# A fused attention-and-expert block: one-hot operands in PSUM, halved low parts, and new loads and orders

## What was changed

- A position is computed into spare columns of the PSUM bank that TensorE filled with the ranks. The one-hots read it there, and the bank is kept until the last of them. The base of each expert is added by a matmul.
- The one-hots and `packed` are laid out as pairs of tokens; `packed` is made in two operations instead of one.
- Each low part is made in two operations of half the size.
- `gap`, two small operations, moves from VectorE to GpSimd.
- Batch 0's x is loaded in 4 pieces and its w1 in 2; the router's weights are loaded from ScalarE's queue, and the zeroed pad row is stored after batch 0's loads.
- The orders of all five engines and the places of the fillers are new (two excerpts shown).

```diff
...
-    "smooth w2 2, low 16, smooth w1 3, low 17, low 18, low 19, residual 2, low 20, low 21, low 22, low 23, gather 0, "
-    "gate times up 3, gather 1, root 2 3, gather 2, deviation 2 2, gather 3, gather 4, smooth w2 3, gather 5, "
...
+    "low 18, smooth w2 2, low 19, deviation 2 1, gap 0, low 20, low 21, low 22, low 23, gate times up 3, gather 0, "
+    "residual 2, gather 1, gather 2, gather 3, root 2 3, deviation 2 2, smooth w2 3, gather 4, gather 5, gather 6, "
...
-    "a scales 2, smooth x 3, w2 scales 2, x scales 3, choose 0, w1 scales 3, product 2 2, place 0, list 0, table 0, "
-    "w2 columns 3, indices 0, product 1 3, moments 2 2, a columns 3, smoothing 2 3, x low 0, smooth a 3, x low 1, "
...
+    "moments 2 1, smoothing 2 2, smooth a 2, a scales 2, w2 scales 2, choose 0, product 1 3, place 0, list 0, "
+    "table 0, indices 0, product 2 2, w2 columns 3, x low 0, a columns 3, moments 2 2, smoothing 2 3, up 0, x low 1, "
...
-    ("w1 columns", 0): 14, ("rows 1", 0): 6, ("w1 scale row", 0): 14, ("rows 2 inverse", 0): 16,
-    ("a transposed", 1): 6, ("place", 0): 13, ("sort step", 0): 3, ("sort step", 1): 8, ("sort step", 2): 16,
-    ("sort step", 3): 4,
+    ("w1 columns", 0): 14, ("x columns", 0): 4, ("rows 1", 0): 5, ("w1 scale row", 0): 20, ("rows 1", 1): 4,
+    ("rows 2 inverse", 0): 5, ("w1 transposed", 1): 15, ("a transposed", 0): 6, ("product 2", 0): 4, ("rows 1", 3): 3,
+    ("sort step", 0): 5, ("sort step", 1): 4, ("sort step", 2): 4, ("sort step", 3): 4,
...
+        share = sb("share", [P, P], F32)
...
-        slot = sb("slot", [P, 2, J * E], F32)
         slots = sb("slots", [P, 2, K, J * E], F32)
-        pos = sb("pos", [P, 2, K, J], F32)
-        rounding = sb("rounding", [P, 2, K, J], F32)
-        place_of = sb("place_of", [P, 2, 2, K, J], F16)
-        onehot = sb("onehot", [P, K, 2, P, J], F16)
-        packed = sb("packed", [P, 3, P, J], F16)
+        place_of = sb("place_of", [P, 2, K, J], F32)
+        onehot = sb("onehot", [P, K, 2, J // 2, P, 2], F16)
+        packed = sb("packed", [P, 3, J // 2, P, 2], F16)
...
-            sp.dma_start(rw[:], router_w.rearrange("(c p) e -> p c e", p=P)).then_inc(sem("router_in"), 16)
-
             def load_x(b):
                 if b > 0:
                     sp.wait_ge(sem("xn_ready"), upto(b - 1, J))
-                sp.dma_start(x_in[:], x_dram[b]).then_inc(sem("x_in"), 16)
+                    sp.dma_start(x_in[:], x_dram[b]).then_inc(sem("x_in"), 16)
+                else:
+                    for j in range(J):
+                        sp.dma_start(x_in[:, j], x_dram[b][:, j]).then_inc(sem(f"x_piece{j}"), 16)
 
             def load_w1(b):
                 if b > 0:
                     ring_q.done(sp, "w1 transposed", C - 1, b - 1)
-                sp.dma_start(w1_in[:, :, 0:D], w1_dram[b]).then_inc(sem("w1_in"), 16)
+                    sp.dma_start(w1_in[:, :, 0:D], w1_dram[b]).then_inc(sem("w1_in"), 16)
...
+                    for n in range(2):
+                        half = slice(n * D // 2, (n + 1) * D // 2)
+                        sp.dma_start(w1_in[:, :, half], w1_dram[b][:, :, half]).then_inc(sem(f"w1_half{n}"), 16)
...
-            sp.wait_ge(sem("zeroed"), 1)
-            sp.dma_start(tokens_dram[N:N + P], blank).then_inc(sem("pad_stored"), 16)
...
-                pool.tensor_tensor(lo, staged(k), hi, ALU.subtract).then_inc(sem("lo_done"), 1)
+                for n in range(2):
+                    c = slice(n * hi.shape[1] // 2, (n + 1) * hi.shape[1] // 2)
+                    pool.tensor_tensor(lo[:, c], staged(k)[:, c], hi[:, c], ALU.subtract).then_inc(sem("lo_done"), 1)
...
+            def gap_of(g):
+
+                m = len(GROUPS[g])
+                first = GROUPS[g][0] % 2
+                pool.wait_ge(sem("mask_ready"), g + 1)
+                pool.tensor_tensor(gap[:, 0:m], best[:, 0, 0:m], best[:, 1, 0:m], ALU.subtract).then_inc(sem("gap_made"), 1)
+                pool.wait_ge(sem("gap_made"), g + 1)
+                pool.wait_ge(sem("shift1"), GROUPS[g][-1] + 1)
+                pool.tensor_tensor(gap[:, 0:m], gap[:, 0:m], rstd[:, first:first + m, 1], ALU.mult).then_inc(sem("gap_ready"), 1)
...
-            def moments(which, src, ready, per_batch, b):
+            def moments(which, src, b):
 
                 st, m = stats[:, b % 2, which], mv[:, b % 2, which]
                 for j in range(J):
-                    if j < per_batch:
-                        dve.wait_ge(ready, upto(b, per_batch, j) * (16 if per_batch == 1 else 1))
+                    if which == 0 and b == 0:
+                        dve.wait_ge(sem(f"x_piece{j}"), 16)
+                    elif which == 0 and j == 0:
+                        dve.wait_ge(sem("x_in"), 16 * b)
+                    elif which == 1:
+                        dve.wait_ge(sem("x1_ready"), upto(b, J, j))
...
-                dve.wait_ge(sem("shift1"), GROUPS[g][-1] + 1)
-                then(dve.tensor_tensor(gap[:, 0:m], best[:, 0, 0:m], best[:, 1, 0:m], ALU.subtract))
-                first = GROUPS[g][0] % 2
-                dve.tensor_tensor(gap[:, 0:m], gap[:, 0:m], rstd[:, first:first + m, 1], ALU.mult).then_inc(sem("gap_ready"), 1)
                 rank = ring_x.empty(dve, "place", 0, g)
                 if g > 0:
                     ring_x.emptied(dve, "place", 0, g - 1)
-                then(dve.tensor_tensor(slot[:, 0:m].rearrange("p m (j e) -> p (m j) e", e=E),
-                                       rank[:, 0:m * J * E].rearrange("p (t e) -> p t e", e=E),
-                                       spread(base[g][:], [P, m * J, E], 1), ALU.add))
-                dve.tensor_tensor(base[g + 1][:], rank[:, m * J * E:(m * J + 1) * E], base[g][:], ALU.add).then_inc(ring_x.taken, 1)
+                dve.tensor_copy(base[g + 1][:], rank[:, m * J * E:(m * J + 1) * E]).then_inc(sem("base_ready"), 1)
                 then(dve.tensor_tensor(slots[:, 0:m], chosen[:, 0:m].rearrange("p m k j e -> p m k (j e)"),
-                                       spread(slot[:, 0:m], [P, m, K, J * E], 2), ALU.mult))
-                then(dve.tensor_reduce(pos[:, 0:m], slots[:, 0:m].rearrange("p m k (j e) -> p m k j e", e=E), AX.X, ALU.add))
-
-                then(dve.tensor_scalar(rounding[:, 0:m], pos[:, 0:m], 1.0 / P, 0.5 / P - 0.5, ALU.mult, ALU.add))
-                then(dve.tensor_scalar(place_of[:, 1, 0:m], rounding[:, 0:m], ROUND, ROUND, ALU.add, ALU.subtract))
-                then(dve.scalar_tensor_tensor(out=place_of[:, 0, 0:m], in0=place_of[:, 1, 0:m], scalar=-float(P), in1=pos[:, 0:m],
+                                       spread(rank[:, 0:m * J * E].rearrange("p (m x) -> p m x", m=m), [P, m, K, J * E], 2), ALU.mult))
+                spare = rank[:, 2 * P:2 * P + 4 * m * K * J].rearrange("p (s m k j) -> p s m k j", s=4, m=m, k=K)
+                place_at, pos, rounding = spare[:, 0:2], spare[:, 2], spare[:, 3]
+                then(dve.tensor_reduce(pos, slots[:, 0:m].rearrange("p m k (j e) -> p m k j e", e=E), AX.X, ALU.add))
+
+                then(dve.tensor_scalar(rounding, pos, 1.0 / P, 0.5 / P - 0.5, ALU.mult, ALU.add))
+                then(dve.tensor_scalar(place_of[:, 0:m], rounding, ROUND, ROUND, ALU.add, ALU.subtract))
+                then(dve.tensor_scalar(place_at[:, 1], rounding, ROUND, ROUND, ALU.add, ALU.subtract))
+                then(dve.scalar_tensor_tensor(out=place_at[:, 0], in0=place_of[:, 0:m], scalar=-float(P), in1=pos,
                                               op0=ALU.mult, op1=ALU.add))
 
                 for n, b in enumerate(GROUPS[g]):
...
 
                             after_sort(step - K)
                         for s in range(2):
-                            then(dve.tensor_tensor(onehot[:, k, s], number[:], spread(place_of[:, s, n, k], [P, P, J], 1), ALU.is_equal))
+                            ins = dve.tensor_tensor(onehot[:, k, s], spread(number[:, :, 0:2], [P, J // 2, P, 2], 1),
+                                                    spread(place_at[:, s, n, k].rearrange("p (h i) -> p h i", i=2), [P, J // 2, P, 2], 2),
+                                                    ALU.is_equal)
+                            if n == m - 1 and k == K - 1 and s == 1:
+                                ins.then_inc(ring_x.taken, 1)
+                                ring_x.emptied(dve, "place", 0, g)
+                            else:
+                                then(ins)
                         if n == 0 and k == 0:
                             batches = slice(GROUPS[g][0], GROUPS[g][-1] + 1)
                             dve.wait_ge(sem("weighed"), g + 1)
                             then(dve.tensor_tensor(values[:, 2, batches], weight[:, 0:m], values[:, 1, batches], ALU.subtract))
                         if step > 0:
                             after_sort(step - 1)
-                        dve.tensor_tensor(packed[:], spread(onehot[:, k, 0], [P, 3, P, J], 1), spread(values[:, :, b, k], [P, 3, P, J], 2),
```

(87 more changed lines are left out.)

## The computation

```python
# layer 1, per batch; w1 is (512, 512), w2 is (512, 256)
def smooth_quant_linear(x, w):
    s = max(sqrt(max(amax(|x|, 0), EPS) / max(amax(|w|, 0), EPS)), EPS)
    xs, ws = x / s, w * s
    x_scale = max(amax(|xs|, -1), EPS) / 127;  w_scale = max(amax(|ws|, -1), EPS) / 127
    x_q, w_q = clip(round(xs / x_scale)), clip(round(ws / w_scale))
    return x_q @ w_q.T * x_scale * w_scale.T
gate, up = split(smooth_quant_linear(layernorm(x), w1))
x1 = x + smooth_quant_linear(silu(gate) * up, w2)
# layer 2; 8 experts, D = 512, F = 256
xn2 = layernorm(x1)
weights, experts = top_k(softmax(xn2 @ router_w), 2)      # weights scaled to sum to 1
out = x1 + sum over the 2 experts of weight * ((silu(xn2 @ gate[e]) * (xn2 @ up[e])) @ down[e])
```

## Baseline

| What | Value |
|---|---|
| Time, median of 3 runs | 412.88 us (410.58 to 438.5) |
| Profiled execution | 408.86 us, span 406.9 us |
| Busy of span: PE / DVE / ACT / POOL | 84% / 57% / 51% / 60% |
| PE busy in 0 to 50, 50 to 100, 100 to 150, 150 to 175 us | 34.9, 35.6, 43.7, 19.2 us |
| DVE busy in the same stretches | 29.3, 42.3, 43.4, 22.8 us |
| PE busy in 250 to 300, 300 to 350 us | 49.0, 49.8 us |
| Low part of a gate or up matrix, line 567, POOL | 16 operations, 2172 ns each |
| One-hots (line 842) on the chain of waits | 2.2% of the span |
| GpSimd's wait for the first list of gather indices (line 913) | 10.3 us, once |

### Profiler output for the unedited kernel

How to read it: one execution, slowest core, us unless ns; L and a number is a source line. 1 busy time by engine, 2 the same in 40 slices (tenths; PEclk the granted TensorE clock), 3 DMA queues, 4 the chain that set the end, 5 groups by cost and what they waited for, 6 DMA issues and landing times.

```text
span 406.9 us, 6243 instructions
## 1 busy us (share of the span) xinstructions
PE 343.2 (84%) x1860; PEld 204.4 (50%) x1860; DVE 233.6 (57%) x512; ACT 206.3 (51%) x386; POOL 244.3 (60%) x264
## 2 busy tenths in 40 slices
PE   5767867876987886889989988999999999999960
PEld 3435425564656753467545634555555555545420
DVE  1675888799698999875855674333333333333310
ACT  1439669968776657151942545344444343434330
POOL 5374896999577965266237314546667666666340
PEclk9898989998699599895999999999999999999995
DMA  6840934739546562203471373655876567766552
GB/s 207 278 163 16 345 156 146 268 102 363 155 157 217 197 207 67 89 26 87 103 226 27 53 234 105 120 107 88 151 123 118 98 111 131 116 138 108 82 70 26
DMA packets 26590, 56.77 MB, mean 140 GB/s; under 512 B 2560, under 2 KB 12800, under 8 KB 24512
## 3 DMA queue, kind: packets, MB, share of 16 engines
q0 software_dynamic: 8736, 20.45, 27.9%
q1 hardware_dynamic: 17824, 35.93, 25.3%
HBM read 37.50 MB, written 18.87 MB: 139 GB/s over the span
## 4 chain that ended last, share of the span: by engine, by line
PE 48%; DVE 24%; POOL 8%; issue 7%; ACT 6%; DMA 4%; POOLq 0%; DVEq 0%; SPq 0%; ACTq 0%
PE bank_h L1255 19%; PE bank_q L1276 9%; DVE rmax L725 5%; PE bank_q L1127 4%; PE bank_t L1240 3%; DVE amax L695 3%; PE bank_t L1127 3%; PE bank_q L1178 2%; DVE xn L737 2%; DVE onehot L842 2%; PE bank_r L1212 2%; PE bank_h L1155 2%; DMA w_in<-tokens,gather_at 2%; PE bank_r L1266 1%; DVE packed L849 1%
## 5 line engine op out<-in xcount | busy, mean ns | idle before, releaser
L1255 PE MATMUL bank_h<-gu_hi,xT 128*128 x312 | 104.6, 381 | 1.4 <-DVE xT L928 1.2
L1255 PE MATMUL bank_h<-gu_lo,xT 128*128 x156 | 59.6, 382 | 0.0
L928 DVE SCALAR_TENSOR_TENSOR xT<-bank_t,xT 128x512 f16<-128x512 f32 x39 | 26.8, 690 | 53.9 <-ACT xT L1056 53.7
L1276 PE MATMUL bank_q<-dn_hi,aT 128*128 x156 | 52.8, 379 | 2.3 <-DVE aT L946 2.0
L1255 PEld LDWEIGHTS bank_h<-gu_hi,xT 128*128 128x128 f16 x312 | 30.7, 98 | 31.4 <-issue 3.0
L639 POOL DMA_INDIRECT w_in<-tokens,gather_at x30 | 29.9, 997 | 20.4 <-DVE gather_at L913 10.3
L567 POOL TENSOR_TENSOR gu_lo<-stage,gu_hi 128x1024 bf16<-128x1024 f32 x16 | 34.6, 2172 | 12.2 <-ACT gu_hi L1013 12.1
L936 DVE SCALAR_TENSOR_TENSOR gated<-bank_h,gated 128x256 f32<-128x256 f32 x39 | 16.5, 423 | 33.1 <-ACT gated L1063 33.1
L695 DVE TENSOR_REDUCE amax<-bank_t 128x1 f32<-128x512 f32 x48 | 31.0, 684 | 6.7 <-PE bank_t L1127 6.6
L660 POOL DMA_INDIRECT out<-h,scatter_at x17 | 26.9, 1584 | 13.0 <-DMA out<-h,scatter_at 4.7
L1063 ACT ACTIVATE gated<-bank_h 128x256 f32<-128x256 f32 x39 | 15.0, 384 | 37.3 <-PE bank_h L1255 37.3
(11 more groups left out here) (192 smaller groups left out, 741.0 us busy)
## 6 DMA issues: line engine op xcount, KB each, us to landing
x_in<-in_x SPq DMA_DIRECT2D x4, 1024.0 KB, 5.2
w_in<-in_fside_BxS2xS SPq DMA_DIRECT2D x4, 1024.0 KB, 5.3
stage<-in_L_ffn_gate_proj SPq DMA_DIRECT2D x8, 512.0 KB, 5.1
stage<-in_L_ffn_up_proj SPq DMA_DIRECT2D x8, 512.0 KB, 4.1
stage<-in_L_ffn_down_proj SPq DMA_DIRECT2D x8, 512.0 KB, 4.6
x<-in_x SPq DMA_DIRECT2D x4, 1024.0 KB, 6.7
out<-x SPq DMA_DIRECT2D x4, 1024.0 KB, 7.5
tokens<-xn SPq DMA_DIRECT2D x4, 1024.0 KB, 6.3
```

Source lines behind the costliest of these rows:

```text
L928: dve.scalar_tensor_tensor(out=xT[i % 2][:, 1].rearrange("p c t -> p (c t)"), in0=bank, scalar=X_SCALE, in1=xT[i % 2][:, 0].rearrange("p c ...
L1255: ins = pe.matmul(bank, xT[i % 2][:, part, c], rhs[:, cols], start=(c == 0 and m == 0), stop=(c == C - 1 and m == 2))
L1276: ins = pe.matmul(bank, aT[i % 2][:, part, c], rhs[:, cols], start=(c == 0 and n == 0), stop=(c == FC - 1 and n == 2))
```

## Expected

TensorE was taken as full from 250 us on, so gains had to come ahead, where VectorE is fullest. 1.8 + 3.5 + 3.2 - 0.5 = 8 us, with 1.5 us for new orders, gave 403.5 us, range 396 to 411.

## On the chip

Faster: a run takes 2.7% less time than it did.

The kernel after takes 401.1 us (median; before 411.7 us), a ratio of 0.973 with a 95% interval of 0.967 to 0.979. Run again beside other kernels it took 401.3 us, 0.979 (0.972 to 0.985), so the gain is clear, but whether it exceeds 2% is clear only from the first measurement. The ratios and their intervals compare fast runs with fast runs, without those that the chip's slower state prolonged. The rows of after come from an execution of 398.67 us with a span of 396.1 us and a mean granted clock of 0.962, which is among its quickest; single times between two points of it carry that advantage.

What follows compares the result with a forecast made beforehand.

Steps and rivals of the forecast that it cites:

- if the early gains reach the full stretch of TensorE: Condition on the 8 us sum: savings ahead of 250 us must carry through to where TensorE is full.
- From 250 us on TensorE is full: Late stretch: TensorE busy 49 of 50 us, its tiles unchanged, so any gain must come ahead, where VectorE is fullest.
- GpSimd waits 10.3 us for the first list of gather indices: Ahead of the gathers: GpSimd waits 10.3 us for the first list, which stands behind choose, place and sort on VectorE.
- 1.5 us for the new orders: All engines' queues: new orders may add or take a few us; counted as 1.5 us gained.
- One-hots with their positions in PSUM, 5.5 us for the first group's eight: VectorE's one-hots: priced at 686 ns each with a PSUM operand; 5.5 us instead of 9.0, 3.5 us less.
- Halved low parts should halve the delays of the small operations, 2 us: Choose and place on VectorE: halved low parts on GpSimd halve what is left of small operations' delays, about 2 us.
- Start, 1.8 us from loading the first x in pieces: Kernel start: x in pieces, its load first in the queue, removes the wait before the first statistics, 1.8 us.
- The way to slower: GpSimd's queue: gap 0 and batch 3's product may end after the indices; first tiles 9 us later, 422 us; slower 0.07.

## Review

### Why the prediction was right in its time and wrong in its sum

The forecast was 403.5 us, with a range of 396 to 411, from 412.9 us before; measured were 401.1 us, and 411.7 before. The direction and the size came out, but the sum behind them was put together wrongly: it counted separate savings of the operations, 8 us in all, and 1.5 us for new orders. That the total is so near is in part luck: the halved low parts, the delays of the small operations and the start gave less than counted, while the fillers and the shorter matmuls of the sort, which the sum did not have, gave more.

**Main cause.** The gain of some 10 us is made ahead of the late tiles, and it is a joint one: the shorter operations of choosing, placing and sorting pay in full only together with fillers (idle matmuls that TensorE runs while it waits) cut to the shorter waits, and with an order that bears the longer hold on a bank. With the old orders and fillers the new operations took 412.3 us (before 411.1), and 407.7 (before 411.0) when the bank was given back at once. With the new orders and fillers the old operations took 409.7 (before 411.1). With the old fillers alone put back, the kernel after took 409.4 instead of 401.3, so 8.1 us hang on the fillers once the operations are short. What the new orders are worth with the new fillers and operations was not run by itself.

- *The step that failed: "if the early gains reach the full stretch of TensorE".* The forecast named this condition and then took it for met by the operations themselves. They don't meet it. With the old operations in the new orders, the first gather was issued 4.6 us earlier than before, and with the new operations in the old orders 5 us earlier; yet tile 9, the first of the late tiles, began 1.6 and 3.2 us later (one profiled execution each). With the old fillers ahead of the ranks (13) and of the third sort step (16), which take 2.97 and 4.44 us, TensorE is still busy with them when VectorE delivers sooner, and the way from the mask of the choice to the end of the one-hots is 25.8 us instead of 18.6. And with the old order TensorE stood 5.4 us for the bank that is now kept; with the bank given back at once (and the positions in SBUF) that wait went, and the time fell from 412.3 to 407.7 us. The forecast did not price the kept bank or the fillers at all.
- *"From 250 us on TensorE is full", with VectorE the fullest engine ahead of that.* This holds only up to 175 us, and barely (VectorE busy for 137.8 us, TensorE for 133.4). From 175 to 250 us TensorE was already busy for 69.5 of 75 us and VectorE for 49.3, so a lead won at the first gather meets an engine that has little slack. After, TensorE has less to do there: the four sort steps of that stretch are 0.7 us shorter each, and its mean granted clock was 0.98 instead of 0.93; with only the orders and fillers new it was 0.91, with only the operations and loads new 0.89.
- *"GpSimd waits 10.3 us for the first list of gather indices".* This was misread. The wait is for the second list, whose gathers (`w_in`) begin at 246.5 us; those of the first (`stage`) begin at 178.0:

```profile
L639 POOL DMA_INDIRECT w_in<-tokens,gather_at x30: 941/1008/1034, 246.5 to 375.5; - x30
L639 POOL DMA_INDIRECT stage<-tokens,gather_at x9: 944/999/1256, 178.0 to 220.3; - x9
POOL w_in L639 <- DVE gather_at L913: 10.3, 1, 10.3
```

  For the first list GpSimd did not wait; it came 3.7 us after the indices, since it was still at the last low part. After, the wait for the second list is 9.8 us.
- *"1.5 us for the new orders".* New orders and fillers alone gave 1.4 us by the medians, which is no difference within the interval (0.995 to 1.003). As a term by itself it was near; what failed is to set orders beside the operations as one more term, when the operations gave nothing beside the old orders and fillers.
- *One-hots with their positions in PSUM, 5.5 us for the first group's eight.* Their price was right: 684 ns each, 5.5 us. The way from the first of them to the end of the eighth fell from 13.9 us (155.0 to 168.9) to 10.9 (150.7 to 161.6). That PSUM was the reason is not shown: with positions in SBUF and the low parts halved it was 11.2 us, and the total 403.0 us, not clearly longer.
- *Halved low parts should halve the delays of the small operations, 2 us.* This mechanism failed. The delay is real: before, `work` took 2.08 us and ended with a low part. With halves in the old order the longest was 1.08 us, but four operations were held instead of two, and choose still took 6.4 us (before 6.9). With whole low parts in the new order it took 3.4 us, as after. The order took the low parts out of its way, not their size.
- *Start, 1.8 us from loading the first x in pieces.* The statistics began only 1.3 us earlier, because the operation that stays ahead of them started 0.6 us later (6.99 us). With the old loads put back the kernel took 0.9 us more, not told apart from none.
- *What the forecast missed on the good side.* The sort's matmuls fell from 520 to 330 ns, since the columns that they read now lie 4 bytes apart instead of 8. A sort step of four went from 1.54 to 0.85 us; eight of them are 5.5 us, four of these in the stretch where TensorE is nearly full. With the old layout alone put back the kernel took 403.7 us.
- *The way to slower.* The forecast feared two things in GpSimd's order: gap 0 ahead of the last four low parts, and the product of gate and up of batch 3 ahead of the first gather. GpSimd stood 1.2 us for the first; the last low part was done at 158.1 us, 8 us ahead of the indices. The product ended at 166.0 us, only 0.3 us ahead of the indices (166.3), so there the margin was thin. The first gather came 0.9 us after the indices. Before, the last low part had held the first gather until 177.97 us.

The granted clock goes along with part of the gain. Over the runs its mean was 0.932 before, 0.954 after and 0.936 after with the old fillers. Runs at like clocks (0.940 to 0.949) took 408.6 to 412.0 us before, and 403.2 and 404.2 us after, some 6 us apart, and 407.4 to 409.2 us after with the old fillers; runs of after at 0.958 to 0.965 took 398.7 to 402.3. Stretches of 5 us show where it matters (length, busy us of TensorE, its weight loads, VectorE, ScalarE, GpSimd, then the granted clock, DMA share and GB/s), before and then after:

```profile
100.00:105.00 5.00, 5.00 (x24) 4.69 (x24) 3.11 (x7) 3.81 (x7) 2.75 (x2) 0.50 0.82 265
...
185.00:190.00 5.00, 5.00 (x24) 4.55 (x25) 1.44 (x3) 1.31 (x4) 4.08 (x9) 0.50 0.18 52
```

```profile
135.00:140.00 5.00, 4.71 (x30) 4.28 (x28) 4.46 (x10) 2.96 (x7) 4.35 (x3) 0.70 0.36 108
...
185.00:190.00 5.00, 5.00 (x27) 2.53 (x26) 4.62 (x16) 2.92 (x8) 1.81 (x2) 1.00 0.69 238
```

Before, TensorE was busy all through 100 to 105 and 185 to 190 us at the lower level, 1.2 GHz (granted 0.50). After, the second stretch runs at 2.4 GHz throughout (1.00). The fall to 0.936 with the old fillers shows that much of the clock's rise hangs on the fillers; by which of them, no run here separates.

### What to carry to other kernels

When engines follow fixed orders and idle matmuls fill their waits, price a faster operation together with the fillers cut to its old length: TensorE may now be the one that is late, busy with nothing. Look also for whoever needs a buffer that a change holds longer; it may stand far down another engine's order. Savings on such a kernel don't add, so test a change with each part left out and not only each part alone.

### What was not expected of the hardware

A matmul over 384 columns of f16 took 520 ns when its columns lay 8 bytes apart, and 330 ns at 4 bytes, both at 2.4 GHz (granted 1.00 around the matmuls at 203.4 us before and at 159.2 us after). Four in a row took 1.54 and 0.85 us. With the old layout alone put back into the kernel after, the 520 ns came back. The one-hots, which the same matmuls load as weights, changed their layout too (117 and 97 ns a load), and no run here changes one of the two alone. The Trainium skill, "SBUF — State Buffer", section "Door 1: The DMA port swizzle", says that SBUF has lines of 16 bytes and that two hits in a line are enough for full bandwidth. Columns 8 bytes apart make two hits per line, and yet they were slower here; for these matmuls the measurement decides.
